# Cross-attention queries from seven half-block products in place of eight, spread over four quarters and kept in DRAM

**Profile.** How to read it: one execution, slowest core, us unless ns; L and a number is a source line. 1 busy time by engine, 2 the same in 40 slices (tenths; PEclk the granted TensorE clock), 3 DMA queues, 4 the chain that set the end, 5 groups by cost and what they waited for, 6 DMA issues and landing times.

```text
span 1014.7 us, 17571 instructions
## 1 busy us (share of the span) xinstructions
PE 994.2 (98%) x5408; PEld 835.7 (82%) x5408; DVE 697.1 (69%) x2185; ACT 604.2 (60%) x1939; POOL 228.9 (23%) x217
## 2 busy tenths in 40 slices
PE   8998998999999999999999999999999999999998
PEld 7877776787888888888888888888888888888886
DVE  7338888698978767666666765755756765856456
ACT  3127868434343377767666676767676676767531
POOL 2604513634647311010101011110101010110100
PEclk9999999999999999999999999999999999999999
DMA  8201101444534432222212211311321221310102
GB/s 266 63 22 42 54 11 33 125 158 154 196 143 169 146 130 85 67 73 66 81 62 66 77 54 48 104 65 41 110 66 41 88 78 42 98 57 21 33 1 84
DMA packets 52597, 84.20 MB, mean 83 GB/s; under 512 B 7232, under 2 KB 14400, under 8 KB 52544
## 3 DMA queue, kind: packets, MB, share of 16 engines
q1 hardware_dynamic: 49680, 82.33, 25.2%
q10 hardware_dynamic: 2864, 1.22, 0.5%
HBM read 64.65 MB, written 18.87 MB: 82 GB/s over the span
## 4 chain that ended last, share of the span: by engine, by line
PE 91%; DVE 3%; ACT 2%; POOL 1%; issue 1%; DMA 1%; SPq 0%; ACTq 0%; POOLq 0%; DVEq 0%
PE bank L1361 24%; PE bank L1363 24%; PE bank L1362 24%; PE bank L1605 5%; PE bank L1623 5%; PE bank L1455 2%; PE bank L1494 1%; PE bank L1464 1%; PE bank L1685 1%; PE bank L1699 1%; ACT pt L806 1%; ACT sc L668 1%; DVE sc L1032 1%; PE bank L1369 1%; DMA ring<-in_ctx_t 0%
## 5 line engine op out<-in xcount | busy, mean ns | idle before, releaser
L806 ACT COPY pt<-blocks 32x128 f32<-32x128 f32 x720 | 213.6, 297 | 15.2 <-DVE blocks L1213 6.3
L452 POOL TENSOR_TENSOR bm<-maskb,pb 128x512 f32<-128x512 bf16 x64 | 75.4, 1178 | 548.6 <-DVE nmx L1177 548.6
L773 ACT ACTIVATE sc<-sc,nmx 128x128 f32<-128x128 f32 x256 | 99.8, 391 | 114.0 <-DVE nmx L1177 114.0
L1177 DVE CUSTOM_DVE_ANT_0 sc<-bank,bm 128x128 f32<-128x128 f32 x256 | 58.9, 286 | 78.2 <-issue 78.1
L1361 PE MATMUL bank<-r_x,r_a 128*128 128x512 f32 x256 | 105.1, 411 | 0.0
L1361 PE MATMUL bank<-r_q,r_o 128*128 128x512 f32 x256 | 100.8, 394 | 0.5 <-DVE r_o L1206 0.5
L1362 PE MATMUL bank<-r_x,r_a 128*128 128x512 f32 x256 | 99.9, 390 | 0.0
L1363 PE MATMUL bank<-r_x,r_a 128*128 128x512 f32 x256 | 99.9, 390 | 0.0
L1361 PE MATMUL bank<-r_q,r_c 128*128 128x512 f32 x256 | 99.8, 390 | 0.0
L1363 PE MATMUL bank<-r_q,r_o 128*128 128x512 f32 x256 | 99.7, 389 | 0.0
L1362 PE MATMUL bank<-r_q,r_o 128*128 128x512 f32 x256 | 99.6, 389 | 0.0
(11 more groups left out here) (229 smaller groups left out, 2327.3 us busy)
## 6 DMA issues: line engine op xcount, KB each, us to landing
ring<-in_xv SPq DMA_DIRECT2D x32, 256.0 KB, 2.7
ring<-in_xk SPq DMA_DIRECT2D x32, 256.0 KB, 2.9
kt<-keys SPq DMA_DIRECT2D x32, 256.0 KB, 2.6
ring<-in_xq SPq DMA_DIRECT2D x32, 256.0 KB, 3.9
ring<-in_xo SPq DMA_DIRECT2D x32, 256.0 KB, 3.9
kt_b<-keys SPq DMA_DIRECT2D x32, 256.0 KB, 2.7
ring<-in_ctx_t SPq DMA_DIRECT2D x16, 256.0 KB, 2.8
keys<-sc SPq DMA_DIRECT2D x16, 256.0 KB, 2.0
```

What stands on the lines that cost most here:

```text
L452: nc.gpsimd.tensor_tensor(bm[:, q % 2, :, :], maskb[:, HB * n:HB * n + HB, :], pb[:, h, :].unsqueeze(1).broadcast_to((P, HB, P)), ALU.add)\
L773: nc.scalar.activation(t, t, ACT.Exp, scale=-1.0, bias=nmx[:, 0, b:b + 1], accum_out=sums[:, 0, b:b + 1]).then_inc(xs_exp, 1)
L806: ins = nc.scalar.copy(pt_b[j * SQ:(j + 1) * SQ, :, i * SQ:(i + 1) * SQ], turned_in[i * SQ:(i + 1) * SQ, j, :, :])
L1177: nc.vector.tensor_tensor_reduce(scb[:, b, :], SX[:, b * P:(b + 1) * P], bm[:, q % 2, b, :], -1.0, BIG, ALU.add, ALU.min, nmx[:, 0, b:b + ...
```

**Timings so far.**

| what | before |
| --- | --- |
| median of three runs, us | 1017.83 (1017.18 to 1017.83) |
| the profiled execution, us | 1016.48 |
| its span in the trace, us | 1014.7 |
| TensorE matmul busy, us (share of the span) | 994.2 (98%) |
| VectorE / ScalarE / GpSimd busy, us | 697.1 / 604.2 / 228.9 |
| share of the chain of waits that lies on TensorE | 91% |
| granted TensorE clock, of full speed | 1.00 |

**Computes.**

```python
def rmsnorm(x, weight):                       # eps 1e-5
    return x * rsqrt(mean(square(x), -1, keepdims=True) + 1e-5) * weight

def xattn(hidden_states, key_value_states, attention_mask, position_bias, ln_weight, w_q, w_k, w_v, w_out):
    B, LQ, LK, D, H, DH = (8, 128, 128, 512, 32, 128)   # as run
    x = rmsnorm(hidden_states, ln_weight)
    h_q = (x @ w_q.T).reshape(B, LQ, H, DH)
    h_k = (key_value_states @ w_k.T).reshape(B, LK, H, DH)
    h_v = (key_value_states @ w_v.T).reshape(B, LK, H, DH)
    score = einsum('bqhd,bkhd->bhqk', h_q, h_k) + position_bias[None]
    m = attention_mask[:, None]
    score = where(m, softmax(where(m, score, -inf), -1), 0.0)
    attn = einsum('bhqk,bkhd->bqhd', score, h_v).reshape(B, LQ, H * DH)
    return hidden_states + attn @ w_out.T

x = x + self_attention(layernorm(x))          # convolution to q, k, v, 16 heads of 64, projection
x = x + xattn(layernorm(x), ctx, mask, ...)   # the part that the change is about
x = x + low_rank_experts(layernorm(x))        # 8 experts of rank 16, gated by a softmax
```

**Patch.**

- The first eight query tiles (4 heads, both halves) are made whole, in one block between the keys and the attention loop: two stay in SBUF, six are stored in a new DRAM tensor.
- The queries of the other 28 heads are made by pairs of heads as the keys are, by seven half-block products (6 matmuls each) for what were eight. A pair takes four quarters: products A11 and A12 in the first, S2 and S3 in the second, A22 and S1 in the third, S4 in the fourth. All of them go to one bank; the sums that join them run on VectorE, one copy on ScalarE. The results go to DRAM one group ahead and come back one tile for each quarter. The last group and the end behind it make no queries.
- The raw weight halves and their sums: loads to a buffer of their own, GpSimd makes the sums, ScalarE the high parts at the end of a quarter, VectorE the low parts at the end of its quarter. The splits of whole query weights on VectorE go, as does ScalarE's copy of the queries.
- The sums of token blocks (T1, T2, T4 on GpSimd, T3 on VectorE) are made once, at the start of the loop.
- In the self-attention the second half of the normalization moves from VectorE to GpSimd, and the key copy with its bias from ScalarE to VectorE. Adapter weights are loaded late, into space that is shared.

The core of the diff:

```diff
+Q_STEP = [("A11", "A12"), ("S2", "S3"), ("A22", "S1"), ("S4", None)]
+Q_SLOT = {"A11": 0, "A12": 1, "S2": 2, "S3": 3, "A22": 0, "S1": 1, "S4": 2}
+Q_OLD = {"A11": ("A22", 1), "A12": ("S1", 1), "S2": ("S4", 1), "S3": ("S3", 1), "A22": ("A11", 0), "S1": ("A12", 0),
+         "S4": ("S2", 0)}
+Q_TAKEN = {"A12": "c1", "S2": "C11", "S3": "u2", "A22": "u3", "S1": "C21", "S4": "u4"}
+QP = XH // 2 - 2
...
+def step(g, q):
+
+    return 2 * g + (q - 1) // GROUP, Q_STEP[(q - 1) % GROUP]
+
+
+def next_halves(g, q):
+
+    r, names = step(g, q + 1) if q < 8 else (2 * g + 2, Q_STEP[0])
+    return (r, names) if not isinstance(r, int) or r < QP else (r, ())
...
+            def query_store(m, r, p):
+
+                sp.wait_ge(q_dv, 7 * r + KEY_SUMS[m])
+                sp.dma_start(tile_at(ques, p + GROUP * (int(m[2]) - 1) + int(m[1]) - 1), q_out[m]).then_inc(q_st[m], 16)
+
+            def query_weights(g, u, after):
+
+                sp.wait_ge(qw_lo, after)
+                sp.dma_start(qw[:, u % 2, :], xq[bass.ds(GROUP * g + GROUP + u, 1), :, :].rearrange("a p c -> (a p) c"))\
+                    .then_inc(qw_ld[u % 2], 16)
...
+            def query_hi(name, r):
+
+                if name[0] == "S":
+                    act.wait_ge(qs_raw, 4 * r + int(name[1]))
+                else:
+                    u = int(name == "A22")
+                    act.wait_ge(qw_ld[u], 16 * r + 16)
+                old, back = Q_OLD[name]
+                if isinstance(r, int) and r < back:
+                    act.wait_ge(xq_mm, 8)
+                else:
+                    act.wait_ge(q_mm, 7 * (r - back) + KEY_HALF[old] + 1)
+                nc.scalar.activation(q_w[:, Q_SLOT[name], 0, :], q_raw(name), ACT.Copy).then_inc(qw_hi, 1)
+
+            def query_first(r):
+                act.wait_ge(q_mm, 7 * r + 1)
+                if isinstance(r, int) and r == 0:
+                    act.wait_ge(xq_st[0], 32)
+                else:
+                    act.wait_ge(q_st["C12"], 16 * r)
+                nc.scalar.copy(q_x, J0[:, :]).then_inc(q_c1, 1)
...
-            def queries(c):
-                act.wait_ge(xq_mm, c + 1)
-                nc.scalar.copy(qt[:], J0[:, :]).then_inc(xq_sb, 1)
...
-                queries(c + 1)
...
+                if isinstance(c, int) and c < 2:
+                    token_hi("T3", c, t3_raw, 3 * c + 3)
+                if making:
+                    r, names = next_halves(g, q)
+                    for name in names:
+                        if name:
+                            query_hi(name, r)
...
+            def query_lo(name, r):
+                if name == "A22":
+                    dve.wait_ge(qs_raw, 4 * r + 4)
+                dve.wait_ge(qw_hi, 7 * r + KEY_HALF[name] + 1)
+                nc.vector.tensor_tensor(q_w[:, Q_SLOT[name], 1, :], q_raw(name), q_w[:, Q_SLOT[name], 0, :].bitcast(F32),
+                                        ALU.subtract).then_inc(qw_lo, 1)
+
+            def query_sum(name, r):
+
+                def put(m, dst, a, with_=None):
+                    if with_:
+                        dve.wait_ge(q_dv, 7 * r + KEY_SUMS[with_])
+                    nc.vector.tensor_tensor(dst, a, J0[:, :], ALU.add).then_inc(q_dv, 1)
+
+                dve.wait_ge(q_mm, 7 * r + KEY_HALF[name] + 1)
+                first = isinstance(r, int) and r == 0
+                if name == "A12":
+                    dve.wait_ge(q_c1, r + 1)
+                    if first:
+                        dve.wait_ge(xq_st[2], 32)
+                    else:
+                        dve.wait_ge(q_st["C21"], 16 * r)
+                    put("C11", q_z, q_x)
+                elif name == "S2":
+                    put("u2", q_x, q_x)
+                elif name == "S3":
+                    if first:
+                        dve.wait_ge(xq_st[1], 32)
+                    else:
+                        dve.wait_ge(q_st["C22"], 16 * r)
+                    put("u3", q_y, q_x, "u2")
+                elif name == "A22":
+                    dve.wait_ge(q_st["C11"], 16 * r + 16)
+                    put("C21", q_z, q_y, "u3")
+                elif name == "S1":
+                    put("C22", q_y, q_y)
+                    put("u4", q_x, q_x)
+                elif name == "S4":
+                    put("C12", q_x, q_x, "u4")
...
+                    if making and step(g, q)[1][0] != "A11":
+                        query_sum(step(g, q)[1][0], step(g, q)[0])
...
+            def quarter_end(g, q):
+
+                if isinstance(g, int) and g == GROUPS - 1:
+                    return
+                if q and step(g, q)[1][1]:
+                    query_sum(step(g, q)[1][1], step(g, q)[0])
+                r, names = next_halves(g, q)
+                for name in names:
+                    if name:
+                        query_lo(name, r)
...
+                    quarter(g, q, True, True, adds)
+                    if isinstance(c, int) and c == 1:
+                        third_sum(1)
+                        token_lo("T3", 1, 8)
+                    quarter_end(g, q)
                     if q == 1 and later:
                         dve.wait_ge(xo_mm, 8 * g)
                         split("o", 3, 1)
                     if last:
                         continue
-                    if q == 4:
-                        dve.wait_ge(xq_mm, c + 2)
-                        split("q", 0)
-                        split("q", 1)
-                    elif q == 5:
-                        dve.wait_ge(xq_mm, c + 2)
-                        split("q", 2)
-                    elif q == 6:
-                        dve.wait_ge(xo_mm, c - 1)
-                        split("o", 0)
-                        dve.wait_ge(xq_mm, c + 2)
-                        split("q", 3)
...
+            def first_queries(d):
+                h, n = d % GROUP, d // GROUP
+                if n == 0:
+                    pe.wait_ge(w_lo, G0 + SLOT["q"][h] + 1)
+                if d > 1:
+                    pe.wait_ge(xq_sb, d - 1)
+                queries(bank[d % 2], h, n)
+
+            def query_product(name, r):
+
+
+                pe.wait_ge(qw_lo, 7 * r + KEY_HALF[name] + 1)
+                if name == "A11":
+                    if not isinstance(r, int) or r:
+                        pe.wait_ge(q_dv, 7 * r)
+                elif name == "A12":
+                    pe.wait_ge(q_c1, r + 1)
+                else:
+                    pe.wait_ge(q_dv, 7 * r + KEY_SUMS[Q_TAKEN[name]])
+                src = {"A11": (0, 0), "A12": (1, 0), "S4": (1, 1), "S2": "T2", "S3": "T3", "A22": "T4", "S1": "T1"}[name]
+                if isinstance(r, int) and r == 0 and isinstance(src, str):
+                    pe.wait_ge(tx_lo, {"T2": 5, "T3": 8, "T4": 8, "T1": 8}[src])
+                for kt in range(2):
+                    if isinstance(src, str):
+                        def factor(s):
+                            return tx[src][:, s, kt, :]
+                    else:
+                        def factor(s):
+                            return xt_r[:, s, 2 * src[0] + kt, src[1] * HALF:(src[1] + 1) * HALF]
+                    ins = three(J0[:, :], lambda s: q_w[:, Q_SLOT[name], s, kt * P:(kt + 1) * P], factor, kt == 0, kt == 1)
+                ins.then_inc(q_mm, 1)
...
-                if n_next == 0:
-                    pe.wait_ge(w_lo, PER_GROUP * g + G0 + PER_GROUP * ((q + 1) // 8) + SLOT["q"][h_next] + 1)
-                if first:
-                    pe.wait_ge(k_dv, joined("u3", KP - 1))
-                queries(J0, h_next, n_next)
-                if back and first:
+                if making:
+                    query_product(step(g, q)[1][0], step(g, q)[0])
+                if back:
                     values_out()
                 pe.wait_ge(xv_sb, c + 4)
                 if not tail:
@@ -1641,13 +1956,18 @@
                     if isinstance(c, int) and c == 0:
                         pe.wait_ge(k_dv, joined("C21", KP - 1))
                     if q == GROUP:
-                        pe.wait_ge(w_lo, at + PER_GROUP + GROUP)
+                        pe.wait_ge(w_lo, LOOPED + PER_LOOP * g + GROUP)
                     xvalues(J1[:, :], HB * (1 - n) + q % GROUP)
                 else:
                     column_sums()
+                if making and step(g, q)[1][1]:
+                    query_product(step(g, q)[1][1], step(g, q)[0])
...
+            for d in range(1, 8):
+                first_queries(d)
+            pe.wait_ge(k_dv, joined("C12", KP - 1))
             quarter(0, 0, False)
```

More of the change, by code:

```diff
@@ L290, in key_slot, with q_raw, x_part @@
             return slot_of(KEY_POS + 2 * p + (name in ("A21", "A22")))
+        def q_raw(name):
+            if name[0] == "S":
+                return sraw[:, int(name[1]) - 1, :]
+            at = 0 if name in ("A11", "A21") else KH
+            return qw[:, int(name in ("A21", "A22")), at:at + KH]
+        def x_part(rows, cols, kt, half):
```

(122 more changed lines are left out.)

212 lines of the change are left out of this document (154 added, 58 removed).

**Effect.** The edit cost 8.3% of the run time.

| what | before | after |
| --- | --- | --- |
| median of four runs each, us | 1017.5 (1016.66 to 1017.83) | 1101.26 (1098.96 to 1102.42) |
| ratio after to before, 95% interval | 1 | 1.0825 (1.0811 to 1.084) |
| span of the profiled execution, us | 1014.7 | 1100.6 |
| TensorE matmul busy, us (share) | 994.2 (98%) | 1009.0 (92%) |
| VectorE / ScalarE / GpSimd busy, us | 697.1 / 604.2 / 228.9 | 776.8 / 612.4 / 309.2 |

What follows compares the result with a forecast made beforehand. The prediction took waits between VectorE and ScalarE, with VectorE's work behind them, to bound the loop in place of TensorE: 1017.8 + 56 (seven groups) + 17 (block ahead) + 6 (first quarters) - 9 (last group) = 1088 us, range 1058 to 1112.

Steps and rivals of the forecast that it cites:

- TensorE saves 84 matmuls: Attention loop: 12 of 96 query matmuls go from each group of eight quarters, 84 in all, saving TensorE 16 to 20 us.
- The circle of waits: Attention loop: VectorE's low parts wait for ScalarE's late high parts, 9.45 us from one quarter's maxima to the next quarter's start.
- VectorE's weight splits and adds of outputs: Attention loop, per group: eight weight splits at 1.15 us and two pairs of adds at 1.28 us, no longer hidden.
- The loop loses 56 us: Seven groups of the attention loop: each takes about 88 us with hand-offs, against 80, losing 56 us.
- The block of first queries and the first quarters cost 23 us: Start of the loop: the block of queries ahead adds 17 us, the first quarters, which also make token sums, 6.
- The last group gives back 9 us: Last group of the loop, without queries: gives back only about 9 us, since ScalarE's chain then limits it.
- The rival: Attention loop: VectorE gets low parts early, TensorE stays the limit, 84 matmuls are saved; about 1002 us; chance of faster 0.07.

**Why the prediction was right.**

The kernel was forecast at 1088 us and took 1101.26, inside the stated range of 1058 to 1112. The main cause of the measured loss is the one that was forecast: VectorE ends a quarter (one head for half of the batch) with low parts of the next query weights (an fp32 factor is used as a high and a low part) that wait for ScalarE's high parts, and ScalarE makes those only behind its copies of turned blocks and values. With the high parts alone moved ahead of these copies, the kernel took 1049.84 us, so that 51 of the 84 us went away. With only this order put into the kernel before, as copies and subtractions that serve nothing, it took 1086.88 us in place of 1016.76.

The mechanism held; the sizes held less well. The sum had three terms (the loop, its start, the last group), and between the two traces each came out worse than forecast, by 2.5, 8.5 and 4.9 us; the range was wide enough for them.

- **TensorE saves 84 matmuls.** Right in count (5408 to 5324), and worth nothing in time: the loop left TensorE's limit. In 100 us of the loop TensorE got 447 matmuls done where it had got 524, with 10% of its time idle.
- **The circle of waits is 9.45 us from one quarter's row maxima to the next (maxima, exponentials, normalizing, copies, high parts, low parts).** Measured 9.36 where nothing else is behind it. Summing it from the kernel before works because every link is an instruction that already ran there; only its place in the order is new.
- **VectorE's weight splits and adds of outputs, behind the circle, no longer hide.** Right: quarters with one output split took 10.4 to 11.1 us, the one with four value splits 13.9. Moving just the output splits into VectorE's idle time, ahead of the low parts, brought the kernel to 1084.08 us, with the same instructions. The Trainium skill, in PSUM — Partial Sum Buffer, section "Engine vs sequencer instructions", says that the queues of ScalarE, VectorE and GpSimd are strict FIFO; the trace agrees: in one quarter VectorE stood idle for 1.58 us with a split behind the wait, and with the split put ahead it ran there and 0.48 us of idle time was left.
- **The loop loses 56 us.** Measured 58.5 for seven groups of eight quarters, 88.3 us a group in the mean against the 88 of the forecast. The agreement is a little lucky: four turns of the loop cost 3.0 us each that were not foreseen (last section); without them a group takes 86.5 us, about the 87 that splits, adds and bare circles were to take before any hand-offs.
- **The block of first queries and the first quarters cost 23 us.** Too small: 31.5. The seven further products are an estimated 19.0 (2.72 us each), and a wait for their weights 1.8; the sums of token blocks, which are on GpSimd until 380 us and then go through ScalarE and VectorE, hold the first maxima back by 5.9 more, and the first quarter is 4.2 longer. Most of that 4.2 is the circle again: with only the order put into the kernel before, its first quarter took 9.43 us in place of 5.97.
- **The last group gives back 9 us.** Too much: 4.1. Its first three quarters did fall to 8.5 us, but the two in which the end of the program begins got longer: 11.0 and 10.5 where they were 9.7 and 9.3. Where TensorE had queries to make before, it now stands for 2.18 and 2.55 us until the low part of the attention outputs is made, and behind each wait its granted clock was 0.50 for close to 3 us, so that matmuls of 512 columns started 0.43 us apart in place of 0.23.

The rival, that TensorE stays the limit and the kernel takes about 1002 us, needed the low parts early. Even with the high parts moved to where ScalarE is idle, the kernel stays 3.3% above the one before: its seven groups take 567.3 us against 559.4, the quarter of the value splits 12.57 us, and the block ahead of the loop is not paid back. That part was not tried further.

**What to carry to other kernels.**

When a change hands one engine's list a new wait at its end, draw the circle: from one instruction through all waits, in program order of every engine, back to the same instruction in the next round. Add to it the whole duration of what stands behind the wait in the same list. If the sum is longer than the round of the busiest engine, the saving there is void, though no engine is full: here the bare circle alone would have been no loss (eight of 9.36 us are 74.9, against 79.7 for a group before); the splits and adds behind it made it one. Before counting instructions saved, look where in the lists the new ones stand: here five lines moved in ScalarE's program were worth 51 us.

**What was not expected of the hardware.**

**The turn of a loop can cost time.** In the changed kernel VectorE stands for 2.25 to 2.33 us at each of four turns of its loop, between the last split of a group's last quarter and the adds of the next group's first, and for 0.55 to 0.58 more amid the maxima behind:

```profile
657.99 0.70 DVE L1101 TENSOR_TENSOR r_q<-ring,r_q 128x512 fp32r<-128x512 f32 x1
660.95 1.28 DVE L1520 TENSOR_TENSOR acc<-acc,bank 128x512 f32<-128x512 f32 x2 [2.26 <-issue]
...
663.24 0.29 DVE L1458 CUSTOM_DVE_ANT_0 sc<-bank,bm 128x128 f32<-128x128 f32 x1 [0.58 <-issue]
```

No semaphore that the profile shows released it, and the same place costs nothing where the program is unrolled: the quarter from the last maxima of a group to the first of the next takes 11.60 us there and 13.95 to 14.03 at the turns, and the one behind it 10.4 and 11.1, so a turn costs 3.0 us. One of the two queues of instruction transfers, 480 to 960 us, of the changed kernel and then of the run with only the order of high and low parts put into the kernel before, whose loop shows no such pause (packets, MB, share):

```profile
q14 instruction: 28, 0.23, 0.2%
```

```profile
q14 instruction: 2, 0.02, 0.0%
```

One such packet falls between 658.6 and 661, inside the first pause, and two more between 661 and 665. The Trainium skill, in Runtime: NRT & Kernel Launch, section "Instruction fetch mechanics", says that a taken branch to a target outside a small window of instructions waits for a fetch; the packets agree with that, though the view does not tell which engine they serve. No run changed the length of the loop alone, so the cause is argued here, not shown.

**VectorE's instructions can get longer beside GpSimd.** Three low parts of token sums, the first two while GpSimd makes sums without a break, the last when it had ended:

```profile
365.78 1.23 DVE L1388 TENSOR_TENSOR r_a<-vals,r_a 128x512 fp32r<-128x512 f32 x1
366.94 1.23 DVE L1388 TENSOR_TENSOR t<-vals,t 128x512 fp32r<-128x512 f32 x1
...
380.71 0.69 DVE L1388 TENSOR_TENSOR r_a<-vals,r_a 128x512 fp32r<-128x512 f32 x1 [1.84 <-ACT r_a L944]
```

The same instruction takes 1.23 us or 0.69. Not every overlap costs VectorE: one low part in between, at 369.23, took 0.78 us while GpSimd's own sum took 1.73. In the loop, VectorE's product of probabilities and 1/sum, 128x512, took 1.22 us when it started at 729.36, just behind a GpSimd sum at 729.30 (0.73 us); a group later it started at 819.06, just ahead of that sum, and took 0.69 while the sum took 1.20. That quarter was 11.03 us long in the first case and 10.50 in the second. The Trainium skill, in SBUF — State Buffer, section "Who interferes with whom", says that a VectorE instruction with two SBUF inputs contends with a GpSimd instruction that reads SBUF, and these rows agree.

**The clock fell behind stalls, but not behind all of them.** In the first quarters TensorE sat idle for 4.63 and 6.89 us; here are the stretches behind, and one behind a turn of the loop (length in us, busy time and instructions of TensorE, of its weight loads, of VectorE, ScalarE and GpSimd, then granted clock, DMA share and GB/s):

```profile
384.50:393.30 8.80, 2.00 (x8) 1.71 (x8) 3.82 (x11) 6.23 (x21) 1.05 (x1) 0.50 0.21 70
393.40:397.60 4.20, 4.20 (x13) 3.62 (x14) 2.87 (x14) 2.23 (x9) 1.17 (x1) 0.50 0.02 6
...
402.00:410.00 8.00, 8.00 (x45) 6.89 (x44) 5.53 (x19) 4.44 (x15) 1.17 (x1) 1.00 0.31 98
...
666.00:669.00 3.00, 2.79 (x7) 1.72 (x7) 2.93 (x7) 2.17 (x8) 0.00 (x0) 0.50 0.00 0
```

The granted clock was 0.50, that is 1.2 GHz of 2.4, and eight score matmuls took 2.05 us where they took 1.05 at full clock. The last row lies behind a wait of 2.36 us; the clock fell in the same way behind a wait of 2.33 us at the turn at 751 us, and behind the 1.78 us in the block of first queries (0.52 from 361.9 to 365.2). Behind the turns at 571 and 840 us, with waits of 2.38 and 2.37 us, it stayed at 1.00. What told these apart no run shows. From 405 to 960 us the mean was 0.99, so the clock is a small part of the loss.
